# A polynomial graph layer with a top-4 mask: the first two tiles' sums, remainders and loads in another order

**Profile.** The page is one execution under the profiler, slowest core; times in us unless marked ns, Lnnn a source line. Parts: engine busy times, 40 slices in busy tenths (PEclk is TensorE's granted clock), DMA queues, the critical chain, the costliest instruction groups (busy, mean ns, idle before and its releaser), DMA issues.

```text
span 216.3 us, 3718 instructions
## 1 busy us (share of the span) xinstructions
PE 210.8 (97%) x1402; PEld 118.2 (55%) x1402; DVE 164.4 (76%) x290; ACT 51.5 (24%) x68; POOL 80.5 (37%) x108
## 2 busy tenths in 40 slices
PE   7999999999999999999999999999999999999993
PEld 6855555545555555555555555555568655546692
DVE  2897987089931999549999999999449149599984
ACT  4698889131002000002020020120020361100001
POOL 4557597010005000004683664745701502615350
PEclk9999999999999999999999999999999999999998
DMA  6999993999909900160000000100100100000010
GB/s 226 380 407 308 229 197 75 152 181 195 210 21 209 204 0 0 26 167 6 18 18 20 18 20 12 26 18 18 27 6 3 33 10 0 20 13 18 16 35 6
DMA packets 34410, 19.20 MB, mean 89 GB/s; under 512 B 31268, under 2 KB 31496, under 8 KB 34396
## 3 DMA queue, kind: packets, MB, share of 16 engines
q1 hardware_dynamic: 31198, 16.74, 32.4%
q0 software_dynamic: 1408, 1.44, 2.8%
q10 hardware_dynamic: 1790, 0.83, 1.5%
HBM read 11.83 MB, written 0.71 MB: 58 GB/s over the span
## 4 chain that ended last, share of the span: by engine, by line
PE 97%; ACT 1%; DVE 1%; issue 0%; POOL 0%; POOLq 0%; DVEq 0%
PE acc L780 85%; PE acc L864 4%; PE acc L751 2%; PE acc L858 2%; PE tp L768 1%; PE acc L935 1%; PE acc L873 1%; PE acc L942 1%; PE acc L954 1%; ACT RT L374 0%; PE acc L946 0%; PE acc L793 0%; PE acc L871 0%; DVE row_b L663 0%; ACT std L435 0%
## 5 line engine op out<-in xcount | busy, mean ns | idle before, releaser
L780 PE MATMUL acc<-RH,RT 128*128 128x512 f16 (+3 forms) x651 | 143.4, 348 | 0.2 <-ACT RT L374 0.2
L780 PEld LDWEIGHTS acc<-RH,RT 128*128 (+1 forms) x651 | 62.8, 98 | 58.4 <-issue 0.7
L780 PE MATMUL acc<-RL,RT 128*128 128x512 f16 (+4 forms) x341 | 85.5, 347 | 0.0
L342 POOL DMA_INDIRECT row_b<-y_scratch,idx x44 | 50.4, 1145 | 82.0 <-DVE idx L634 68.8
L780 PEld LDWEIGHTS acc<-RL,RT 128*128 (+3 forms) x341 | 33.0, 97 | 30.4
L416 ACT ACTIVATE prod<-acc,t1s 128x1354 f32<-128x1354 f32 x8 | 11.1, 1386 | 54.0 <-PE acc L780 33.9
L611 DVE SCALAR_TENSOR_TENSOR prod<-A,c,prod 128x1354 f32<-128x1354 f32 (+1 forms) x9 | 14.5, 1610 | 11.9 <-ACT prod L425 6.0
L571 DVE SCALAR_TENSOR_TENSOR row_a<-A,row_b 128x1354 bf16<-128x1354 f32 (+1 forms) x11 | 16.5, 1565 | 8.0 <-DMA row_b<-col_scratch 8.0
L627 DVE TENSOR_TENSOR prod<-prod,row_a 128x1354 f32<-128x1354 f32 (+5 forms) x14 | 17.7, 1268 | 5.6 <-DMA row_a<-col_scratch 5.1
L571 DVE SCALAR_TENSOR_TENSOR row_b<-A,row_a 128x1354 bf16<-128x1354 f32 (+1 forms) x11 | 16.5, 1569 | 6.4 <-DMA row_a<-col_scratch 6.4
L508 DVE SCALAR_TENSOR_TENSOR RL<-A,rdS,RH 128x1354 f16<-128x1354 f32 (+1 forms) x11 | 18.2, 1658 | 3.8 <-ACT RH L359 3.3
(11 more groups left out here) (124 smaller groups left out, 154.6 us busy)
## 6 DMA issues: line engine op xcount, KB each, us to landing
A<-adj_dram SPq DMA_DIRECT2D x8, 677.0 KB, 11.7
row_a<-col_scratch SPq DMA_DIRECT2D x2, 677.0 KB, 5.2
row_b<-y_scratch,idx POOLq DMA_INDIRECT x44, 2.4
row_b<-col_scratch SPq DMA_DIRECT2D x1, 677.0 KB, 5.6
A<-adj_dram SPq DMA_DIRECT2D x2, 320.0 KB, 4.5
prod<-xt_dram SPq DMA_DIRECT2D x1, 384.0 KB, 4.2
A<-adj_dram ACTq DMA_DIRECT2D x1, 357.0 KB, 3.6
A<-adj_dram SPq DMA_DIRECT2D x1, 357.0 KB, 6.2
```

Of the source, the lines that this page charges most:

```text
L342: pool.indirect_dma_start(z[0:P, q % 2, k, :], None, y_dram[:, :], bass.IndirectOffsetOnAxis(ap=idx[0:P, q % 2, k:k + 1], axis=0)).then_in ...
L780: last = nc.tensor.matmul(acc[0:m, place, to:to + z_ - a], RT[0:rows_k, block_k, bass.ds(i * P, m)], moving[0:rows_k, k, a:z_], start=k == ...
```

**Old kernel.**

- time, median of 3 runs: 218.55 us (218.45 to 218.62)
- profiled execution: time, span: 218.24 us, 216.3 us
- TensorE busy: 210.8 us (97%)
- VectorE busy: 164.4 us (76%)
- ScalarE busy: 51.5 us (24%)
- granted TensorE clock, mean: 0.997
- issues on SyncE's queue: tile 0 left, x, tile 1 left, tile 1 right: 0.72, 1.17, 1.63, 2.11 us

**Reference program.**

```python
# adj: 1354 x 1354, x: 1354 x 64, k = 4
S = laplacian(adj)              # adj / sqrt(row sum of i) / sqrt(row sum of j)
t = sigmoid(theta)
S = I + t[0] * S + t[1] * S @ S
S = laplacian(S)
rank = argsort(argsort(-S, axis=-1), axis=-1)
S = S * (rank < k)              # the four largest of each row
out = layernorm(x + (S @ x) @ W.T + b)
```

**Change tried.** Tile 0's remainder is formed in two instructions, the left half as soon as the left high part is there and the right half after the right one. ScalarE sums tile 1's left half ahead of the copy of tile 0's first blocks, and the whole of tile 2 ahead of the copy of tile 1's first blocks. Tile 1's left half is issued ahead of x. The projection's first portion has five pairs and its second one, where it was four and two.

```diff
-    Y_CUTS = (4, 6)
+    Y_CUTS = (5, 6)
...
             sp.dma_start(A[:, 0, 0:HALF], adj[0:P, 0:HALF]).then_inc(left_landed[0], 16)
+            sp.dma_start(A[:, 1, 0:HALF], adj[P:2 * P, 0:HALF]).then_inc(left_landed[1], 16)
             sp.dma_start(xt_sb, x_t[:, :]).then_inc(small_landed, 16)
-            sp.dma_start(A[:, 1, 0:HALF], adj[P:2 * P, 0:HALF]).then_inc(left_landed[1], 16)
             sp.dma_start(A[:, 1, HALF:N], adj[P:2 * P, HALF:N]).then_inc(adj_landed[1], 16)
...
             left_sum(0)
             right_hi(0)
+            left_sum(1)
             copy_first(0)
-            left_sum(1)
             right_hi(1)
+            row_sum(2)
             copy_first(1)
-            row_sum(2)
...
+            def lo_half(t, a, z_, hi):
+
+                dve.wait_ge(hi, t + 1)
+                return nc.vector.scalar_tensor_tensor(out=RL[:, t, a:z_], in0=A[:, t, a:z_], scalar=rdS[:, t:t + 1],
+                                                      in1=RH[:, t, a:z_], op0=ALU.mult, op1=ALU.subtract)
...
             left_hi(0)
-            lo_part(0)
+            lo_half(0, 0, HALF, hi_left)
+            lo_half(0, HALF, N, hi_right).then_inc(lo_ready, 1)
             left_hi(1)
             fill(1)
             lo_part(1)
```

**Forecast.** TensorE was taken to bound the kernel. One projection pair (about 0.22 us) moved into its idle gap, against ScalarE's copy slipping 0.05 to 0.1 us, gave 0.12 to 0.2 us less: 218.4 us from 218.55, range 218.1 to 218.75.

**Effect.** About level: a run takes 0.13% less time than it did.

The kernel after takes 218.12 us (median of 21 runs, 217.98 to 218.34), the kernel before on the same chip 218.41 us (21 runs, 218.15 to 218.62). The ratio is 0.9987 (0.9981 to 0.9993): 0.29 us less, or 0.13%.

What follows compares the result with a forecast made beforehand.

Steps and rivals of the forecast that it cites:

- the class within 0.2%: Whole kernel: time changes by at most 0.2% (0.44 us) either way, chance 0.84; faster or slower by more, 0.08 each.
- the term that it was added up from: TensorE idle during ScalarE's first block copy: one more projection pair, about 0.22 us, fills the gap of nearer 0.38 us.
- so that gain ends there: VectorE, after tile 0's halved remainder: freed about 0.3 us sooner, but waits for tile 1's right half, landing at 8.31.
- way to the other side: Load queue: x 0.5 us later than 7.23 delays projections and first product equally, about 219.0 us; slower by over 0.2%, chance 0.08.
- the forecast 0.05 to 0.1 us: ScalarE's first block copy: summing tile 1's left half ahead of it makes the copy slip by 0.05 to 0.1 us.

**Why the prediction was right, and where its reasons were not.**

The prediction said 218.4 us, 0.15 less than 218.55, within 0.2% most likely. Measured were 218.12 us against 218.41 on the same chip, ratio 0.9987 (0.9981 to 0.9993). The sign, the class within 0.2% and the range of 218.1 to 218.75 hold, the range by 0.02 us. The gain is twice the forecast, and most of its reasons fell: the term that it was added up from brought nothing by itself, so that it came out this near is in part luck.

**The main cause is the order of the loads.** With tile 1's left half issued ahead of x and nothing else changed, the kernel took 218.14 us against 218.50 (ratio 0.9990, 0.9981 to 0.9999). With this order kept, leaving the moved projection pair out of the change gave 218.18 us and leaving the halved remainder out gave 218.24, both against 218.48; each of the two alone, with x still second in the queue, brought only 0.04 and 0.13 us. The prediction took this order only as a risk for x and gave tile 0's landing no term.

How the order earns its gain is less firmly shown, from one trace of each kernel. With x in the second place tile 0's left half landed 3.4, 3.9, 4.1 and 3.9 us after its issue in four traces; with tile 1's half there it landed after 3.6 us in all five. In the kernel with only the loads moved, ScalarE's sum of tile 0 began at 4.34 and TensorE's unbroken stretch of products, the dense stretch, at 13.40; in the kernel with only the pair moved they began at 4.66 and 13.72. The way between is 9.06 us in both, so the landing accounts for the whole difference of these two traces. In the trace of before, which the prediction read, tile 0 had landed at its earliest, and the chain that ended last began with TensorE's warm-up matmuls instead, which ran until 6.90. The forecast set a median of 218.55 us against the profile of a 218.24 us execution.

**"The change puts one more projection pair, two matmuls or about 0.22 us, into that gap".** The gap is TensorE's wait for ScalarE's first block copy. This was the whole of the forecast gain, and it failed: the pair alone measured 218.44 against 218.48 us (ratio 0.9999, 0.9990 to 1.0008). TensorE did come 0.23 us sooner from its first product to the transposes of tile 1's first blocks (1.87 us instead of 2.10), and then its weight load waited 0.32 us for VectorE's remainder of tile 1. This second place, where the prediction saw only one, was in the trace of before already:

```profile
10.92 1.66 DVE L508 SCALAR_TENSOR_TENSOR RL<-A,rdS,RH 128x1354 f16<-128x1354 f32 x1
...
12.64 0.24 PEld L768 LDWEIGHTS tp<-ident,RH 128*128 128x128 f16 x2
```

The remainder ended at 12.58, and the weight load that needs it began 0.06 us later; in the run with the pair alone the load that had waited began 0.06 us behind the remainder's end as well (13.04 and 13.10). So TensorE had next to no time to win ahead of this load, even in the trace that the gap was read from. In the whole change the gap is not there to be filled: x lands at 7.49 us, the projections start at 7.53 instead of 7.23, and leaving the pair out changed the time from 218.12 us to 218.18 only.

**"so that gain ends there", of VectorE's 0.3 us.** The prediction let the gain from the halved remainder end at the landing of tile 1's right half at 8.31 us. That held in the one trace with the early tile 0. In the run with the pair alone tile 0 came half a microsecond later, tile 1's right half had landed at 8.1 us, and VectorE began it at 8.78, behind its own undivided remainder. The halves and the pair together, with the loads as before, measured 218.24 against 218.50 us (ratio 0.9988, 0.9979 to 0.9997): each was held up by the engine that the other frees. With the pair alone TensorE waited for VectorE's remainder, and with the halves alone it waited 0.17 us for ScalarE's copy.

**Two ways to the same gain, and no sum of both.** By the ratios the loads alone bring 0.2 us, the halves with the pair 0.26, the whole change 0.28; these runs cannot tell the three apart. What holds the sum back is x: with tile 1 ahead of it, TensorE's dense stretch began 5.9 to 6.1 us behind x's landing in all five traces, and the chain that ended last begins with the issues up to x and x's load. With x one place later again the kernel took 219.29 us against 218.46, with TensorE waiting 1.4 us for it. An estimate of what x holds back: the halves and the pair with x second needed 8.78 us from ScalarE's sum of tile 0 to the dense stretch; in the trace of after the sum began at 4.38, so 13.16 instead of the 13.47 seen. The prediction's way to the other side, x too late, named this mechanism, and its estimate that x would land near 7.23 us was 0.26 short of the 7.49 measured.

**ScalarE's order.** Its copy of the first blocks slipped from 7.43 to 7.54, near the forecast 0.05 to 0.1 us, but that agreement is chance: the 7.43 stood behind the warm-up matmuls. Counted from the start of tile 0's sum, the copy began 3.16 us behind in the trace of after and 2.96 behind with the loads alone, so the slip is 0.20 us; it cost nothing that can be seen, as the projections ran longer than the copy. That the sums of tile 1 and tile 2 come earlier added nothing that can be seen either: the loads alone, without that order, measure the same time. The order was not run by itself, since with x second the sum would have to wait for tile 1's half at 7.2 us.

What stays open is whether x in the second place is what delays tile 0, and why. A 3.4 us landing with x second did occur, and the traces are few. Both halves of tile 0 came late together, though they stand on two queues: 3.9 to 4.1 us and 4.1 to 4.3 us in the three late traces. Between 3.0 and 3.5 us the DMA engines moved 302 to 323 GB/s in these three, and 391 to 425 in the other six, so the late landings go with a lower rate of all loads in that stretch. The Trainium skill, "DMA: Bandwidth & Descriptors", section "Queues, rings and completion order", says that each DMA engine takes turns between the queues that have work, and that a load's semaphore step lands only after the engine's earlier writes, across its queues. No run here shows that this is the path.

**What to carry to other kernels.**

A trace is one execution: before a gap of 0.2 us is priced from it, ask whether that execution lies high or low among the times, and what the gap becomes when the first load lands half a microsecond later. Then follow the engine past the gap to the next thing that it needs: here another engine's result was ready only 0.06 us before it was used. A part that brings nothing alone can be worth its whole price beside another, when two engines take turns in being the last; try the pair. When a load is moved back to let others pass, read what starts behind its landing: here x came to the head of the chain, and it held back what the other parts could give.

**What the runs showed of the hardware that was not expected.**

Which load stands second in the queue went with the landing of the first: 3.4 to 4.1 us after its issue with 384 KB of x second (four traces), 3.6 us in five of five traces with 320 KB of tile 1 second. The first load of the other queue went with it: 3.6 to 4.3 us, and 3.7 to 3.8 us. One place back in the queue cost x 1.1 us more (landing at 8.60 instead of 7.49 us), though only 357 KB went ahead.
